# A transformer layer on one core: both score pairs together, project behind gate-up, and the usual body first behind a runtime test

### What does this kernel compute?

```python
mod = (_silu(L0_c) @ L0_wmod).reshape(L0_c.shape[0], 6, 1, -1)
...
h = _layernorm(x, axis=-1) * (1 + ca) + sa
x = x + ga * _L0_attn_ref(h, L0_attn_wq, L0_attn_wk, L0_attn_wv, L0_attn_wo)
h = _layernorm(x, axis=-1) * (1 + cb) + sb
x = x + gb * _L0_ffn_ref(h, L0_ffn_w_gate_up, L0_ffn_w_proj)
# attention: softmax(q k^T / 4) v, then @ wo.T
# feed-forward: h = silu(gate) * up; rms_norm(h) @ ternary(w_proj).T
```

### What does the change do?

The test of the flag is turned round, so that the usual body stands directly behind it on TensorE and SyncE, and the last block and the last stores are written in both bodies. In a unit TensorE's order becomes: both score pairs, values, then gate-up of step s and project of step s-1. ScalarE's tanh moves behind both exponentials. In turn 0 the last operations of the third quantisation (the OR and what follows) move behind quad 1, and the weight turns one unit on; leaving the first half of project moves from unit 21 to 20, and the last project to unit 30.

```diff
-        AT_TOP, AT_BOUNDS = 26, 28
+        AT_TOP, AT_BOUNDS = 27, 29
-        AT_QUANTISE = ((0, 1, 2, 3, 4), (6, 7, 8, 9, 10), (13, 14, 15, 16, 18))
+        AT_QUANTISE = ((0, 1, 2, 3, 4), (6, 7, 8, 9, 10), (13, 14, 15, 18, 19))
-        AT_W = 19
+        AT_W = 20
-        AT_LEAVE = 21
+        AT_LEAVE = 20
+        AT_LAST_PJ = 30
...
 # SyncE
-            with sp.If(sp.value_load(flag[0:1, 0:1], min_val=0, max_val=1) == 1):
+            with sp.If(sp.value_load(flag[0:1, 0:1], min_val=0, max_val=1) == 0):
+                for i in range(1, BLOCKS):
+                    for g in range(QUADS):
+                        sp.wait_ge(scores_made, (i - 1) * (2 * UNITS) + 2 * KT * (g + 1))
+                        load_quad(g, i)
+                store_last()
+            with sp.Else():
...
 # ScalarE
-                        if p == 0 and ffn and u in AT_FFN:
-                            s = AT_FFN.index(u)
-                            act.wait_ge(gu_made, (i - 1) * STEPS + s + 1)
-                            nc.scalar.activation(tanh_g[:, s % 2, :], gu_ps[:, 0, :], ACT.Tanh,
-                                                 scale=tanh_scale[:]).then_inc(tanh_made, 1)
+                    if ffn and u in AT_FFN:
+                        s = AT_FFN.index(u)
+                        act.wait_ge(gu_made, (i - 1) * STEPS + s + 1)
+                        nc.scalar.activation(tanh_g[:, s % 2, :], gu_ps[:, 0, :], ACT.Tanh,
+                                             scale=tanh_scale[:]).then_inc(tanh_made, 1)
...
 # TensorE
                     scores(i, u, 0, wide)
-                    if ffn and u in AT_FFN:
-                        gate_up(i, AT_FFN.index(u))
+                    scores(i, u, 1, wide)
                     if u >= LAG:
                         weigh(i, u - LAG)
                     if u < LAG and ffn:
                         weigh(i - 1, UNITS + u - LAG)
-                    scores(i, u, 1, wide)
+                    if ffn and u in AT_FFN:
+                        s = AT_FFN.index(u)
+                        gate_up(i, s)
+                        if s:
+                            project(i, s - 1)
                     if ffn:
                         if u in AT_WO:
                             project_attn(i, AT_WO.index(u))
                         if u in AT_H2:
                             turn_normed2(i, AT_H2.index(u))
-                        if u - 1 in AT_FFN:
-                            project(i, AT_FFN.index(u - 1))
+                        if u == AT_LAST_PJ:
+                            project(i, STEPS - 1)
...
-            with pe.If(pe.value_load(flag[0:1, 0:1], min_val=0, max_val=1) == 1):
+            with pe.If(pe.value_load(flag[0:1, 0:1], min_val=0, max_val=1) == 0):
+                all_turns(False)
+                last_block()
+            with pe.Else():
                 pe.wait_ge(misc_free, FIRST_GATE + 1)
                 wide_operands()
                 wide_tops()
                 all_turns(True)
-            with pe.Else():
-                all_turns(False)
-            last_block()
+                last_block()
```

More of the change, by code:

```diff
@@ L496, in _, with store_last @@
             sp.wait_ge(flag_made, 1)
-            with sp.If(sp.value_load(flag[0:1, 0:1], min_val=0, max_val=1) == 1):
+            def store_last():
+                for half in range(2):
+                    at = (BLOCKS - 1) * QT + 2 * half
+                    sp.wait_ge(end_y, half + 1)
+                    sp.dma_start(out_rows[:, at:at + 2, :], y_out[:, half]).then_inc(end_stored, 16)
+                sp.wait_ge(end_stored, 32)
+            with sp.If(sp.value_load(flag[0:1, 0:1], min_val=0, max_val=1) == 0):
[5 more added lines that the diff above has]
+            with sp.Else():
                 def load_block(i):
```

### What does the profiler show before the change?

The page is one execution under the profiler, slowest core; times in us unless marked ns, Lnnn a source line. Parts: engine busy times, 40 slices in busy tenths (PEclk is TensorE's granted clock), DMA queues, the critical chain, the costliest instruction groups (busy, mean ns, idle before and its releaser), DMA issues.

```text
span 434.8 us, 7408 instructions
## 1 busy us (share of the span) xinstructions
PE 400.3 (92%) x2764; PEld 172.2 (40%) x2764; DVE 292.0 (67%) x719; ACT 302.4 (70%) x378; POOL 98.7 (23%) x136
## 2 busy tenths in 40 slices
PE   8999949979989999999999999999999999999993
PEld 7565521113223243343233443432333434349443
DVE  4968589896335766577557565775575657758676
ACT  2436439997997977777979777779797877741341
POOL 3034000000000043253200432431003334310590
PEclk9699968999999999999999999999999999999998
DMA  8924954000000202020300000001000000010001
GB/s 259 352 91 141 267 135 116 20 18 2 20 18 2 55 2 56 1 57 2 103 2 19 2 20 0 20 2 66 2 0 2 1 2 2 0 50 2 1 2 48
DMA packets 17800, 21.24 MB, mean 49 GB/s; under 512 B 2016, under 2 KB 15072, under 8 KB 17760
## 3 DMA queue, kind: packets, MB, share of 16 engines
q1 hardware_dynamic: 16480, 18.62, 14.4%
q0 software_dynamic: 480, 1.57, 1.0%
q10 hardware_dynamic: 800, 0.53, 0.4%
HBM read 13.90 MB, written 6.82 MB: 48 GB/s over the span
## 4 chain that ended last, share of the span: by engine, by line
PE 59%; DVE 22%; ACT 10%; issue 6%; POOL 1%; DMA 1%; DVEq 0%; ACTq 0%; POOLq 0%
PE pv L907 18%; PE scores L894 10%; ACT probs L705 9%; PE ffn L947 7%; PE ffn L961 5%; PE scores L817 4%; DVE w_pos L1493 2%; PE ffn L837 2%; DVE w_neg L1490 2%; PE pv L817 2%; PE scores L1076 2%; DVE pv_squares L1449 2%; DVE w_neg L1212 1%; PE misc L924 1%; PE ffn L924 1%
## 5 line engine op out<-in xcount | busy, mean ns | idle before, releaser
L705 ACT ACTIVATE probs<-scores 128x1024 f32<-128x1024 f32 x235 | 230.9, 1039 | 62.1 <-PE scores L894 61.3
L907 PE MATMUL pv<-probs,v_all 128*32 128x512 f32 x1024 | 137.7, 610 | 3.2 <-DVE pv_squares L1449 3.1
L894 PE MATMUL scores<-q_wide_op,k_wide_op 48*128 48x512 f16 x470 | 89.2, 390 | 9.7 <-issue 4.3
L894 PEld LDWEIGHTS scores<-q_wide_op,k_wide_op 48*128 48x128 f16 x470 | 21.6, 93 | 129.9 <-ACT probs L705 102.4
L947 PE MATMUL ffn<-w_stage,w_gu_t 128*128 128x256 f16 x384 | 50.1, 273 | 6.1 <-DVE w_pos L1493 5.0
L1490 DVE SCALAR_TENSOR_TENSOR w_neg<-w_pos,ffn 128x256 f32<-128x256 f32 x48 | 20.2, 421 | 45.0 <-ACT w_pos L709 44.8
L609 POOL TENSOR_TENSOR w_neg<-w_pos 128x256 f32<-128x256 f32 x42 | 27.4, 652 | 93.1 <-DVE w_pos L1493 93.1
L947 PEld LDWEIGHTS ffn<-w_stage,w_gu_t 128*128 128x128 bf16 x384 | 33.8, 97 | 23.3 <-issue 18.3
L606 POOL TENSOR_TENSOR w_neg<-w_pos 128x256 f32<-128x256 f32 x6 | 4.0, 666 | 166.1 <-DVE w_pos L1493 114.4
L1212 DVE TENSOR_TENSOR w_neg<-w_pos,w_neg 128x256 f16<-128x256 f32 x48 | 34.4, 716 | 1.6
L907 PEld LDWEIGHTS pv<-probs,v_all 128*32 128x32 f32 x1024 | 20.5, 108 | 34.7 <-issue 26.0
(11 more groups left out here) (216 smaller groups left out, 441.5 us busy)
## 6 DMA issues: line engine op xcount, KB each, us to landing
q_wide_op<-q_scratch SPq DMA_DIRECT2D x32, 96.0 KB, 2.3
k_wide_op<-k_scratch SPq DMA_DIRECT2D x16, 192.0 KB, 3.6
x_sb<-_attn_hidden_states_dram SPq DMA_DIRECT2D x4, 512.0 KB, 8.8
w_stage<-in_L_ffn_w_gate_up_dram SPq DMA_DIRECT2D x2, 1024.0 KB, 13.5
q_scratch<-probs SPq DMA_DIRECT2D x8, 256.0 KB, 2.8
out_dram<-w_stage POOLq DMA_DIRECT2D x6, 256.0 KB, 2.6
w_bf<-in_L_wmod_dram SPq DMA_DIRECT2D x1, 1024.0 KB, 9.3
q_scratch<-probs SPq DMA_DIRECT2D x8, 128.0 KB, 3.3
```

Of the source, the lines that this page charges most:

```text
L705: nc.scalar.activation(probs[:, u % RING, p], scores_bank(i, u, p)[:], ACT.Exp).then_inc(probs_made, 1)
L894: ins = mm(scores_bank(i, u, p)[:, e, :], k_op[rows, 2 * g + p, kt * P:(kt + 1) * P], q_op[rows, i % 2, 2 * g + p, :], start=True, stop=True)
L907: ins = mm(pv_ps[32 * h:32 * h + 32, :], v_all[:, i // 2, g, kt, h // 2, :], probs[:, u % RING, h // 2, h % 2, :], start=(kt == 0), stop=( ...
```

### How fast was the old version?

| | before |
|---|---|
| median of 3 runs | 436.55 us (435.14 to 436.62) |
| profiled execution, its own time | 436.56 us, span 434.8 us |
| PE busy | 400.3 us, 92% |
| DVE busy | 292.0 us, 67% |
| ACT busy | 302.4 us, 70% |
| POOL busy | 98.7 us, 23% |
| PE idle before values (L907), ended by pv_squares L1449 | 3.1 us |

### What did the forecast say?

TensorE was taken to set the time in the three feed-forward turns. Gains of 7.5 us (rows), 2 (turn 0 and units without a step) and 2.8 (branch), less 1 (end jump), sum to 11.3: 425.2 us, range 418 to 431.

### Did it help?

Slower: a run takes 1.4% more time than it did.

The changed kernel takes 442.26 us (440.43 to 444.08, 5 runs) against 436.62 us before in the same comparison: ratio 1.0135, 95% interval 1.011 to 1.0159. It is 1.35% slower, where 425.2 us was forecast. The profiled execution has a span of 441.2 us.

What follows compares the result with a forecast made beforehand.

Steps and rivals of the forecast that it cites:

- the term of 7.5 us for the rows: Feed-forward turns: fewer changes of matmul kind save about 0.22 us in each of 48 steps, 10.5 at most, 7.5 taken.
- the slack of tanh and of VectorE's two products: Rows with a step: gate-up ends later, leaving tanh and VectorE's products less slack; hence 7.5 us taken, not 10.5.
- its sign: Later steps of each turn: PE already waits 5.0 us for w_pos, where VectorE also carries the finish and a quad.
- The branch term: Behind the flag's test: issue falls from 4.3 us to about 1.5, 2.8 gained; the jump at the end loses about 1.
- a term of 2 us: Turn 0 and units without a step: weight turns, attention projections and the earlier quad 1 give 2 us.
- The case on the slower side: Every step waits 0.4 us on tanh and VectorE, end jump costs like the first: about 440 us; slower given 0.03.

### Why was the prediction wrong?

It forecast 425.2 us (418 to 431) and faster with a chance of 0.93; the kernel takes 442.26 us, outside the range and on the other side.

**The main cause: values now stand ahead of gate-up, so TensorE has nothing to run while VectorE is late with quad 2.** In each of turns 1 to 3 VectorE computes the inverse root for the finish of the first output half before it takes quad 2 out of the values bank. Before, gate-up (1.05 us) stood between the scores and the values that need that bank, and values did not wait there at all. In the new row TensorE waits 2.29 us there in each of the three turns: the cover is gone, and since gate-up comes later against values, VectorE's steps behind it, and with them the transpose of quad 2, come 1.4 us later too (1.2 of it is the place of gate-up in the row). Behind each of these waits TensorE's clock is at the lower level (in turn 1 granted 0.50, 1.2 GHz: values 1.94 us for 1.06, gate-up 1.89 for 1.05). Between units 24 and 27 the three turns lose 4.1, 3.1 and 3.2 us against before, 10.4 in all. With nothing but the finish moved behind quad 2 the changed kernel took 431.13 us, 11.1 us less than with it in place; with gate-up put back ahead of values (and tanh between the exponentials) it took 435.04 us. The same move of the finish in the kernel before brought only 2.6 us by the medians (434.10 against 436.73 us; 1.4 by the ratio), so it is the new order that made it expensive.

**The step that failed** is the term of 7.5 us for the rows: 0.22 us saved in each of 48 steps, less a little for slack. Its price per row was right, 3.16 us became 2.95, but in place of 7.5 us saved the profiled execution is 9.6 us longer from turn 1 on (3.2 us ahead there, 6.4 behind at the end). The term put the wait of values for quad 2, and the slow clock behind it, at nothing. What went wrong in it:

- It took the slack of tanh and of VectorE's two products for the danger, and read TensorE's 5.0 us of waits of gate-up for w_pos (VectorE's products) as its sign. VectorE was the right engine, the operation was not: that wait fell from 5.0 to 0.5 us, and the wait of values for pv_squares (the transpose of a quad) rose from 3.1 to 10.1, 6.9 of it at quad 2. Of the 5.0 us, 3.1 stood one unit behind quad 2, where VectorE was late because of quad 2 and the finish (1.03 us a turn, and 0.15 once the finish was moved in that kernel); the sign was there and pointed at them.
- It priced a wait at its own length. Here a wait of 2.29 us also cost the speed of what came next. From the values of unit 26 to those of unit 27 it is 5.5, 4.5 and 4.6 us in turns 1, 2 and 3, and 2.95 with the finish moved, at the full clock: 2.6, 1.6 and 1.6 us beside the wait. "TensorE: Matmul & The Clock Gate" of the Trainium skill, section "Part 1: The HAM clock gate", says that the array has two clocks and that the gate follows how busy the engine has lately been. The trace of turn 1 agrees: the granted clock is 1.00 in 184 to 192 us and 0.50 in 195 to 201. It is no fixed price: the 1.45 us wait at unit 10 of turn 0 with the finish moved, and the 2.2 us wait of the kernel before at unit 18 of turn 0, were followed by full-speed groups.
- It counted the rows' saving 16 times a turn. Project had been in the unit after its step, and so in the units without a step (17, 20, 25, 29), which took 2.18 us with it. Without it they hold 1.5 us of TensorE's work and still take 2.3 to 2.4, because TensorE waits there for ScalarE's exponentials, as the chain at unit 17 of turn 2 shows below; the unit behind each gap took over the project. Scores' waits for ScalarE rose from 3.9 to 13.6 us. With the big wait removed a turn was 0.5 us shorter than before (86.0 against 86.5), where the forecast had 2.5, and even that is not the rows': the kernel before with the finish moved takes 86.0 us a turn as well. So, with the finish moved in both, the new rows saved nothing in a turn.

```profile
257.85 0.34 PE scores L898 x2
...
258.27 1.95 ACT probs L709 x2
...
260.27 0.39 PE scores L898 x2
260.66 0.09 issue
260.75 1.07 PE pv L911 x8
```

**The branch term** (a gain of 2.8 us behind the test, about 1 us lost at the end) was right in direction. The wait behind the test fell from 4.3 to 0.4 us. From the issue of the last store to the end of the span it is 3.3 us before (431.47 to 434.8) and 3.7 after (437.47 to 441.2), so the jump over the other body, now at the end, shows as 0.4 us and not as 1. Net, the turned-round test alone took 435.14 us, 1.8 less than the 436.95 beside it, and undoing it in the changed kernel cost 3.0 us by the medians (445.25 against 442.26), with intervals that overlap; the forecast had 1.8 net. "Runtime: NRT & Kernel Launch" of the Trainium skill, section "Instruction fetch mechanics", says that a taken branch to a target outside what is already fetched has to wait for that fetch. The trace agrees with the rule, 4.3 us with the jump and 0.4 without; no row here shows the fetch itself.

**Turn 0** (a term of 2 us, together with the units without a step) did not keep what the branch gave: the start 4.3 us ahead is 0.0 at unit 14, since VectorE's quantisation did not get earlier by as much. TensorE waits 2.5 us for quad 0, and two units then take 2.8 us each at the lower clock, in place of 1.6 and 1.8 in the kernel before. Quad 1, taken out ahead of the third quantisation's OR, gives 2.1 us back at unit 18, as hoped; another 0.9 comes by unit 24, and turn 1 starts 3.2 us ahead.

**The range and the chances.** The case on the slower side, given 0.03, said about 440 us, from 0.4 us of wait in every step and a jump at the end as dear as the first. Its own terms come to about 445: 436.6 less 10.5 and 2 and 2.8, plus 19.2 and 4.3. So that its number lay near the measured 442.26 is luck, and the mechanism was another: the steps hardly wait, and one long wait a turn does it. What stays open: why one wait of 2.2 to 2.5 us is followed by the lower clock and another is not, and why the same wait cost 2.6 us of clock in one turn and 1.6 in the others.

### What carries over to other kernels?

Before moving a group of matmuls that waits for another engine ahead of one that doesn't, look at what its releaser does just before: here VectorE's queue was busy without a gap and so was late, and the group that was moved away had been the cover. The moved group may also feed that queue (here gate-up does), and then makes it later still. Price a long TensorE wait (here 2.3 us) with the groups behind it, not alone; and when rows differ in what bounds them, a saving counts only in the rows that TensorE bounds. Move small work of the releasing engine (here a normalisation's finish) behind the transfer that another engine needs, which was worth 11 us in the new order and 1.4 to 2.6 in the old, for one moved call.

### What did the runs show of the hardware that was not expected?

- Two score pairs back to back take 0.54 us and project behind gate-up 0.44, against 0.32 each and 0.54 apart: changing the kind of matmul costs 0.1 us.
- A wait of 2.29 us was followed by 5.5 us at a granted clock of 0.50 (195.2 to 200.7 us). The same wait in turn 2 was followed by values of 1.30 us and then by gate-up at 1.89 (for 1.05), in turn 3 by values of 1.93 and a project back at 0.60: the price of the same wait differs from turn to turn within one execution.
- A test of a flag on TensorE costs 0.4 us if its body stands directly behind it and 4.3 to 4.7 us if the engine jumps over the other body.
